# Cross-attention and routed experts on one core: value products split in two banks, the last batch's routing chain reordered, weights loaded before rows

### What is the reference?

```python
def attn(x, ctx):                      # x (4, 512, 128), ctx (4, 77, 128), 16 heads of 8
    qry = (x @ w_q + b_q).reshape(B, S, H, d)
    key, val = jnp.split(ctx @ w_kv + b_kv, 2, axis=-1)          # each to (B, Z, H, d)
    logits = jnp.einsum('bshd,bzhd->bhsz', qry, key)
    logits = logits - jnp.triu(jnp.ones((S, Z))) * 1e12
    out = jnp.einsum('bhsz,bzhd->bshd', jax.nn.softmax(logits, axis=-1), val).reshape(B, S, F)
    return out @ w_out + b_out

def ffn(x):                            # 8 experts of width 176, 2 per token, and a shared one
    scores = jax.nn.softmax(x @ gate_w.T, axis=-1)
    _, idx = lax.top_k(scores + gate_b, 2)
    rw = scores at the two chosen experts, 0 elsewhere
    h = silu((x @ w1[e] + b1[e]) * (x @ w3[e] + b3[e]))          # every expert e
    y = sum over e of rw[:, e] * (h @ w2[e] + b2[e])
    z = silu((x @ sw1 + sb1) * (x @ sw3 + sb3)) @ sw2 + sb2
    return y + z

x = x + attn(layernorm(x), ctx)
x = x + ffn(layernorm(x))
```

### What does the change do?

In batch 0 the value products are made in two halves of 10: the first, into the bank `ps_m`, between the queries and the first logits, the second, into `t_bank(1)`, after the first logits. ScalarE places 13 pieces of the first half, then writes the ones, then 7 of the second half, and the last 5 after the first exponentials (before: 14, the ones, the exponentials, 11). Two idle products go, the turning of batch 0's rows moves ahead of the value projection, and the addition of epsilon for batch 1's first layer norm moves into the first tile's logits. In the steps, `residual`, `shift2` and `ties_here` of the last batch go ahead of `p_step`; `stats2_step`, `average2`, `block_counts(1)`, `router_scores`, `choose` and the chain from `slots` to `weights` go ahead of `gate`; `normalise2` goes ahead of `move_ht` on ScalarE, `rank_tokens` ahead of `down` on TensorE, and `move_y` of step 4 behind `weights`. SyncE issues the weights of pairs 0 to 9 before it waits for the rows to have been sent.

```diff
...
 XRING = 7
 CW = Z - 1 + P
 VWIN = 3 * HD
-EARLY_PIECES = 14
+EARLY_PIECES = 20
 NLIST = 8
 NLS = NLIST // 2
 FIRST_LATE = 2 * NLS
...
                     skip_runtime_bounds_check_because="a count of at most 8 comparisons that hold")
                 return rows, second
 
-            def load_pair(s, rows, second):
+            def load_weight(s, second):
+                k = s % RING
+                if s >= RING:
+                    sp.wait_ge(z_done[k], 32 * (s // RING))
+                sp.dma_start(w2_up[k][HS:P, :], w2m[HS:P, bass.ds(second * D, D)]).then_inc(blk_in[k], 16)
+
+            def load_rows(s, rows):
                 k = s % RING
                 if s >= RING:
                     sp.wait_ge(z_done[k], 32 * (s // RING))
                 for i in range(2):
                     sp.dma_start(xblk[k][:, i * ROW:(i + 1) * ROW], xs[bass.ds(rows[i], P), :]).then_inc(blk_in[k], 16)
-                sp.dma_start(w2_up[k][HS:P, :], w2m[HS:P, bass.ds(second * D, D)]).then_inc(blk_in[k], 16)
 
             sp.wait_ge(tab_ready, 1)
             found = [fetch(s) for s in range(NLS)]
+            for s in range(NLS):
+                load_weight(s, found[s][1])
             sp.wait_ge(sent[0], 16 * 2 * NT * 2)
             for s in range(NLS):
-                load_pair(s, *found[s])
+                load_rows(s, found[s][0])
             sp.wait_ge(tab_ready, 2)
             found = [fetch(s) for s in range(NLS, FIRST_LATE)]
+            for s in range(NLS, FIRST_LATE):
+                load_weight(s, found[s - NLS][1])
             sp.wait_ge(sent[1], 16 * 2 * NT)
             for s in range(NLS, FIRST_LATE):
-                load_pair(s, *found[s - NLS])
+                load_rows(s, found[s - NLS][0])
 
             sp.wait_ge(frow_ready, 1)
             _, rows = nc.values_load_multi_w_load_instructions(
...
                 sp.dma_start(xs[bass.ds(rows[e], P), :], fill[e * P:(e + 1) * P, :]).then_inc(fill_in, 16)
             sp.wait_ge(tab_ready, 3)
             found = [fetch(s) for s in range(FIRST_LATE, FIRST_LATE + LATE_AHEAD)]
+            for s in range(FIRST_LATE, FIRST_LATE + LATE_AHEAD):
+                load_weight(s, found[s - FIRST_LATE][1])
             sp.wait_ge(dead_in, 16)
             sp.wait_ge(fill_in, 16 * E)
             sp.wait_ge(sent[2], 16 * 2 * NT)
-            for s in range(FIRST_LATE, NSB):
-                load_pair(s, *(found[s - FIRST_LATE] if s < FIRST_LATE + LATE_AHEAD else fetch(s)))
+            for s in range(FIRST_LATE, FIRST_LATE + LATE_AHEAD):
+                load_rows(s, found[s - FIRST_LATE][0])
+            for s in range(FIRST_LATE + LATE_AHEAD, NSB):
+                rows, second = fetch(s)
+                load_rows(s, rows)
+                load_weight(s, second)
 
             for k in range(RING):
                 sp.wait_ge(z_done[k], 32 * len(range(k, NSB, RING)))
...
                 act.activation(v_sb[0:Z, :], ps_m[0:Z, :], ACT.Copy).then_inc(v_moved, 1)
 
             def place_first_values(pieces):
-                act.wait_ge(vw_zero, 1)
-                act.wait_ge(vw0_ps_ready, 1)
                 for c, h, _, _ in pieces:
-                    v0 = c * VWIN + (h - first_head(c)) * HD
-                    act.activation(vw4[:, 0, c, h * VC:h * VC + HD], ps_m[:, v0:v0 + HD], ACT.Copy,
+                    bank_, c0 = (ps_m[:, :], 0) if c < NZC // 2 else (t_bank(1), NZC // 2)
+                    v0 = (c - c0) * VWIN + (h - first_head(c)) * HD
+                    act.activation(vw4[:, 0, c, h * VC:h * VC + HD], bank_[:, v0:v0 + HD], ACT.Copy,
                                    scale=cst[:, C_ZM + c * HEADS + h:C_ZM + c * HEADS + h + 1]).then_inc(vw0_ready, 1)
 
             def move_xt(b):
...
             act.wait_ge(kv_in, 48)
             act.wait_ge(k_proj, 1)
             act.activation(k_f[:, :], ps_t[:, 0:B * Z], ACT.Identity, bias=bk).then_inc(k_bias, 1)
+            move_xt(0)
             values_moved()
-            move_xt(0)
             act.wait_ge(attn_in, 32)
             act.activation(ident_r[:, :], ident, ACT.Copy).then_inc(mask_ready, 1)
             act.activation(mask_r[:, :].rearrange("p (h z) -> p h z", h=GH),
                            cst[:, C_TRI:C_TRI + Z].unsqueeze(1).broadcast_to([P, GH, Z]), ACT.Copy).then_inc(mask_ready, 1)
             q_upper(0)
-            place_first_values(PIECES[0:EARLY_PIECES])
+            act.wait_ge(vw_zero, 1)
+            act.wait_ge(vw0_ps_ready, 1)
+            place_first_values([p for p in PIECES if p[0] < NZC // 2])
             act.wait_ge(vw_zero_rest, 1)
             act.activation(vw[:, :].rearrange("p (b n v) -> p b n v", b=B, v=VC)[:, :, :, HD],
                            cst[:, C_ZM:C_ZM + NZC * HEADS].unsqueeze(1).broadcast_to([P, B, NZC * HEADS]), ACT.Copy).then_inc(ones_ready, 1)
+            act.wait_ge(vw0_ps_ready, 2)
+            place_first_values([p for p in PIECES[:EARLY_PIECES] if p[0] >= NZC // 2])
             for i in range(NI + 2):
                 b, t = divmod(i, NT)
                 if 1 <= i <= NI:
...
                     move_u(j)
                 if j == 2:
                     move_x2(B - 1)
+                if j == 1:
+                    normalise2(B - 1)
                 if j >= 1:
                     move_ht(j - 1)
-                if j == 1:
-                    normalise2(B - 1)
                 if j < NSTEP:
                     tanh_step(j)
                 if j == 2:
...
                 for i in range(b * NT, (b + 1) * NT):
                     dve.wait_ge(ln1_stats, i + 1)
                     dve.bn_aggr(mv1[:, 2 * i:2 * i + 2], stats1[:, 6 * i:6 * i + 6]).then_inc(ln1_mv, 1)
+
+            def veps1_step(b):
                 dve.wait_ge(ln1_mv, (b + 1) * NT)
                 dve.tensor_scalar(veps1[:, b * NT:(b + 1) * NT],
                                   mv1[:, 2 * b * NT:2 * (b + 1) * NT].rearrange("p (t s) -> p t s", s=2)[:, :, 1], EPS, None,
...
                 dve.tensor_reduce(m, src, AX, ALU.max).then_inc(mx_ready, 1)
                 if t == 3 and b >= 1:
                     shift2(b - 1)
+                if i == 0:
+                    veps1_step(1)
                 dve.wait_ge(mx_ready, i + 1)
                 if i >= 2:
                     dve.wait_ge(pt_ps_ready, 3 * (i - 1))
...
             dve.wait_ge(x0_in, 16)
             stats1_step(0)
             ln1(0)
+            veps1_step(0)
             normalise1_first()
             dve.wait_ge(k_bias, 1)
             dve.tensor_copy(k_hi[:, :], k_f[:, :]).then_inc(k_split, 1)
...
                 if i in (1, 4):
                     stats1_step(2 if i == 1 else 3)
                     ln1(2 if i == 1 else 3)
+                    veps1_step(2 if i == 1 else 3)
                 if i >= 2 and i < NI + 1:
                     normalise(i - 2)
             normalise(NI - 1)
...
                     places(B - 2)
                     split_here(B - 2)
                     weights(B - 2)
-                if j < NSTEP:
-                    p_step(j)
-                if j == 0:
                     residual(B - 1)
                 if j == 1:
                     shift2(B - 1)
                 if j == 3:
                     ties_here(B - 1)
-                if j == 4:
-                    move_y(j - 2)
-                    slots(B - 1)
-                    places(B - 1)
-                    split_here(B - 1)
-                    weights(B - 1)
                 if j < NSTEP:
-                    gate(j)
+                    p_step(j)
                 if j == 0:
                     stats2_step(B - 1)
                     average2(B - 1)
                 if j == 1:
                     block_counts(1)
+                if j == 2:
+                    router_scores(B - 1)
+                if j == 3:
+                    choose(B - 1)
+                if j == 4:
+                    slots(B - 1)
+                    places(B - 1)
+                    split_here(B - 1)
+                    weights(B - 1)
+                    move_y(j - 2)
+                if j < NSTEP:
+                    gate(j)
+                if j == 1:
                     block_rows(1)
                 if j == 2:
-                    router_scores(B - 1)
                     router_softmax(B - 1)
                 if j == 3:
-                    choose(B - 1)
                     carry_step(B - 1)
                 if j == NSTEP + 1:
                     final(1)
...
                         last = pe.matmul(ps_lg[:, g * BANK:g * BANK + QUART], ident_r[:, :], mask_r[:, :], start=False, stop=True)
                 last.then_inc(lg_ready, 1)
 
-            def first_values():
-                pe.wait_ge(v_moved, 1)
-                pe.wait_ge(rep_in, 16)
-                for c in range(NZC):
+            def first_values(c0, dst):
+                for c in range(c0, c0 + NZC // 2):
                     w0 = D + first_head(c) * HD
```

(17 more changed lines are left out.)

### What does the profiler show before the change?

One profiled execution on the slowest core, in us unless ns is written; L12 is line 12 of the kernel. 1 busy time (PEld: TensorE's weight loads), 2 busy tenths in 40 slices (PEclk: granted clock), 3 DMA queues, 4 the chain that ended last, 5 costly groups with the idle time before them and its releaser, 6 DMA issues.

```text
span 213.9 us, 4340 instructions
## 1 busy us (share of the span) xinstructions
PE 180.6 (84%) x1367; PEld 147.6 (69%) x1367; DVE 145.7 (68%) x391; ACT 113.9 (53%) x244; POOL 117.5 (55%) x138
## 2 busy tenths in 40 slices
PE   6673999999899979976885698888899999999760
PEld 6472789898789869875774466555677777777540
DVE  5597387978758996899878578774145445555565
ACT  2409974774776475637324634445356666666500
POOL 1699840501792137722677740577777777877200
PEclk9985799999999999999999969999699999999975
DMA  5700103992200001200113413153444442111294
GB/s 153 227 3 5 10 5 51 399 390 75 76 30 23 0 5 38 66 2 0 38 54 84 119 51 96 48 139 91 120 123 112 108 107 81 53 50 49 77 354 187
DMA packets 17555, 19.76 MB, mean 92 GB/s; under 512 B 6780, under 2 KB 13948, under 8 KB 17261
## 3 DMA queue, kind: packets, MB, share of 16 engines
q1 hardware_dynamic: 14941, 14.17, 22.7%
q0 software_dynamic: 2304, 4.79, 6.5%
q10 hardware_dynamic: 288, 0.52, 0.6%
HBM read 13.52 MB, written 6.91 MB: 96 GB/s over the span
## 4 chain that ended last, share of the span: by engine, by line
PE 32%; DVE 21%; POOL 20%; issue 10%; DMA 8%; ACT 6%; SPq 1%; POOLq 1%; DVEq 0%; ACTq 0%
POOL zs L431 15%; PE ps_m L1087 9%; PE ps_t L1069 5%; DVE lg L676 4%; DVE mx L670 4%; PE ps_lg L1042 3%; PE ps_lg L1188 3%; DMA vw<-zs 3%; POOL xs L422 2%; POOL xs L424 2%; DMA vec<-vecs 2%; ACT vw L507 2%; PE ps_x L1015 2%; PE ps_x L997 2%; PE ps_m L1056 1%
## 5 line engine op out<-in xcount | busy, mean ns | idle before, releaser
L1188 PE MATMUL ps_lg<-w_up_sb,xbt 128*128 (+1 forms) x112 | 40.3, 484 | 0.0
L1087 PEld LDWEIGHTS ps_m<-vw,pt 128*128 128x128 f32 x320 | 37.6, 192 | 2.4 <-issue 1.7
L1087 PE MATMUL ps_m<-vw,pt 128*128 128x99 f32 (+1 forms) x320 | 38.5, 275 | 0.8 <-DVE x_all L685 0.8
L431 POOL DMA_INDIRECT zs<-vw,x_all x28 | 28.7, 1026 | 8.5 <-issue 8.2
L530 ACT ACTIVATE pt<-ps_t 128x512 f32<-128x512 f32 (+1 forms) x48 | 23.5, 526 | 11.7 <-PE ps_t L1069 11.4
L670 DVE TENSOR_REDUCE mx<-ps_lg 128x16 f32<-128x1232 f32 x16 | 23.0, 1437 | 9.8 <-PE ps_lg L1042 7.6
L1069 PE MATMUL ps_t<-cst,lg 128*128 128x128 f32 x160 | 24.7, 287 | 5.8 <-issue 3.3
L853 DVE TENSOR_TENSOR lg<-ps_lg,lg 128x352 f32<-128x352 f32 x28 | 14.6, 522 | 20.0 <-ACT lg L561 19.2
L522 ACT ACTIVATE lg<-lg 128x1232 f32<-128x1232 f32 x16 | 19.8, 1238 | 12.7 <-DVE lg L676 12.7
L861 DVE SCALAR_TENSOR_TENSOR h_sb<-lg 128x352 f32<-128x352 f32 x28 | 14.7, 525 | 16.2 <-ACT lg L573 15.6
L561 ACT ACTIVATE lg<-ps_lg 128x352 f32<-128x352 f32 x28 | 13.0, 463 | 23.9 <-PE ps_lg L1188 23.9
(11 more groups left out here) (186 smaller groups left out, 353.4 us busy)
## 6 DMA issues: line engine op xcount, KB each, us to landing
vw<-zs SPq DMA_DIRECT2D x4, 512.0 KB, 6.1
x_all<-xs SPq DMA_DIRECT2D x28, 66.0 KB, 2.1
w_up_sb<-w_up SPq DMA_DIRECT2D x1, 1584.0 KB, 7.0
up_last_sb<-up_last SPq DMA_DIRECT2D x1, 1584.0 KB, 10.4
pt<-xs SPq DMA_DIRECT2D x12, 66.0 KB, 1.9
x_all<-x SPq DMA_DIRECT2D x1, 768.0 KB, 6.9
w_up<-w2m SPq DMA_DIRECT2D x20, 32.0 KB, 2.1
w2a_sb<-w2a SPq DMA_DIRECT2D x1, 576.0 KB
```

Source lines behind the costliest of these rows:

```text
L431: pool.indirect_dma_start(zs, bass.IndirectOffsetOnAxis(ap=xblk[k][:, i * ROW + P:i * ROW + P + 1].bitcast(u32), axis=0), yo[k][:, i * D:( ...
L1087: last = pe.matmul(ps_m[:, o + w0:o + w1], tile_of(pt[i % 2], c), vw[:, v0 + w0:v0 + w1], start=(c == 0), stop=(c == NZC - 1))
L1188: last = pe.matmul(dst, tile_of(xbt[j % 2], i), w_up_sb[:, cols], start=True, stop=True)
```

### How long did it take before?

| | |
|---|---|
| median of three runs | 217.82 us (216.93 to 220.76) |
| profiled execution, its own time | 215.7 us |
| its span in the profile | 213.9 us |
| TensorE busy | 180.6 us (84%) |
| VectorE busy | 145.7 us (68%) |
| GpSimd busy | 117.5 us (55%) |
| ScalarE busy | 113.9 us (53%) |
| mean granted TensorE clock | 0.94 |
| chain that ended last | PE 32%, DVE 21%, POOL 20%, issue 10%, DMA 8%, ACT 6% |

### Faster or slower?

Run time went down by 2.9%.

| | before | after |
|---|---|---|
| median | 217.38 us (216.49 to 220.76, 4 runs) | 210.59 us (209.0 to 211.64, 4 runs) |
| ratio after to before | | 0.9714, 95% interval 0.9656 to 0.9771 |
| profiled execution, its own time | 215.7 us | 210.71 us |
| its span | 213.9 us | 208.7 us |
| mean granted TensorE clock of it | 0.94 | 0.949 |

On another chip the change was timed again, beside the last experiment: 213.73 us (209.26 to 215.11, 4 runs) against 216.96 us (13 runs), ratio 0.9891, interval 0.9803 to 0.9979.

A forecast was written before the change was run, and what follows sets the result against it. Two places in sequence were taken to set the end: late ScalarE at the start, then GpSimd behind the last batch's routing. The sum was 217.8 - 3.3 - 2.0 = 212.5 us, range 209.8 to 215.8.

The forecast's parts named there:

- 3.3 us from the start: First tile: value products halved, so exponentials start about when the shifted logits are ready; 3.0 to 3.5 us gained.
- 2.0 us from the last batch's routing: Last batch's scores, choice and ranking no longer wait behind gates and products; first send earlier, 2.0 us counted after delays.
- the 2% that the forecast held likeliest: Whole kernel: faster by over 2% given 0.62, within 2% 0.34, slower by over 2% 0.04.
- One small step: Start: the epsilon addition leaves the front of the first maximum, adding a few tenths of a microsecond of gain.
- The forecast that the lead lasts: From start to experts: waits run through TensorE and VectorE without transfers, so most of the 3.0 to 3.5 us is kept.
- some delay from the earlier residual and shift: Last batch's routing: the earlier shift and residual cause delays of 0.5 to 1.5 us, taking some gain back.
- The risk named in the prediction: Start: filler products gone, TensorE's clock stays low two more tiles, some 3 us each, about 218.5 us; no separate chance.
- GpSimd alone sets the time from the first send to the end: Behind the last batch's routing GpSimd is the limit; bringing the last weights forward moves the end one for one.
- The weights ahead of the rows: Loads for the pair steps: rows of pair 8 land about 1 us earlier, mostly hidden by GpSimd's backlog.

The follow-up runs named there:

- the last experiment: The change with the old order of the steps and nine idle products on TensorE ahead of turning the last batch's rows: 214.91 us, ratio to before 0.9928.

### Why was the prediction right?

The prediction was 212.5 us with a range of 209.8 to 215.8 us, as 3.3 us from the start and 2.0 us from the last batch's routing, added one behind the other. The change measured 210.59 us against 217.38 us (ratio 0.9714, interval 0.9656 to 0.9771), and 213.73 us against 216.96 us on a second chip (0.9891, 0.9803 to 0.9979). There the gain is only 1.1% by the ratio, below the 2% that the forecast held likeliest; the shorter routing chain described below stood in its trace too, and the four executions show mean clocks of 0.941 to 0.965 against 0.949 to 0.973 on the first chip.

**The main cause is two shorter waits, one at each end of the attention.** Between the two traces they are 3.44 and 2.75 us of a span 5.20 us shorter, with 1.60 us lost in between. At the start, ScalarE no longer places fourteen pieces and the ones ahead of the first exponentials: the first weighing of the values moved from 27.11 to 23.67 us. Around the expert steps, the last batch's routing no longer stands behind gates and down products: from VectorE's last instruction of `weights` for batch 2 to GpSimd's first send of batch 3 (the chain, below) it took 19.40 us in place of 22.15 us.

**The start was sized right for the trace it was read from.** 3.3 us were forecast, 3.44 us came between the traces of before and after, and 3.10 us with the start's part alone (first weighing at 24.01 us). The reason held as well: the first exponentials began at 16.43 us, when VectorE had subtracted the first maxima, and ScalarE waited 1.06 us for them where it had been 3.0 us late. That the size fitted so well is in part luck. ScalarE had waited for twenty value products, which took 3.30 us at a mean clock of 0.66; ten of them took 1.19 us at 1.00 in another trace, so by an estimate from these two some 0.9 of the 3.0 us were the clock's. With the old start under the new steps they took 4.29 us at a clock of 0.50, and the first weighing came at 29.91 us; with the new start it came at 23.54 to 25.39 us in eight traces. Other pairs of traces would have given 1.7 to 6.4 us.

One small step failed: a few tenths were forecast from taking the addition of epsilon out from ahead of the first maximum. It now stands between the maximum and its subtraction, which began 0.66 us after the maximum was there in place of 0.03. VectorE's addition took 0.82 us (14.22 to 15.04), beside two additions on GpSimd that ended at 15.02; later in the same trace it took 0.17 us. The shifted logits came 0.37 us earlier all the same, because the logits came 0.46 us earlier.

The forecast that the lead lasts was nearly right: with the start alone 2.56 us of it were there at batch 2's last weights, at 110.76 against 113.32 us. In the change's own trace it was 1.84 us, by the clock (below).

**The routing chain was sized right for its order, and its clock was left out.** 2.0 us were forecast by counting waits, less some delay from the earlier residual and shift. The delay came, 0.59 us: the first pair's step on TensorE began 4.99 us behind batch 2's last weights in place of 4.40. In all, 2.75 us came between the traces of before and after. In five traces with the new order the chain took 19.40 to 19.57 us; in the old order with TensorE kept busy through its wait by nine idle products it took 21.64 us at a full clock, in one trace. So some 2.1 us are the order's. In the three traces of the old order without these products it took 22.15, 23.38 and 23.41 us, and in each TensorE's granted clock fell to a mean of 0.50 to 0.57 over 4 us ahead of the last batch's ranking, behind little work and a wait of 1.5 to 2.2 us for VectorE's block counts. So 0.5 to 1.8 us more go with the clock. None of the five traces of the new order shows a fall in that stretch. There TensorE no longer waits for the block counts, which is the likely reason, since the clock stayed up as well in both traces with that wait filled by idle products; but in the change's trace it still waits 1.38 us just ahead. The Trainium skill (TensorE: Matmul & The Clock Gate, section "What's actually happening") has the array clock at 1.2 or 2.4 GHz by how busy the engine has been; the rows agree: products of one shape took 1.88 us at a granted clock near 0.5 and 1.06 us at 1.00.

**The clock adds chance on both sides.** The risk named in the prediction, that without the filler products TensorE stays at its lower level for two more tiles at the start, did not come with the change: its clock was 0.50 from 15 to 20 us and 0.97 from 20 to 25 us, against 0.50 and 0.56 before. It came with the old start: with the change less its start the clock was 0.50 from 15 to 25 us. But the change's own trace lost 1.60 us at 74 to 78 us, where the clock was 0.61 behind the same wait of 1.50 us that left it at 1.00 in the trace of before. The Trainium skill (TensorE: Matmul & The Clock Gate, section "What's actually happening") has the monitor that sets the clock running freely, not restarted with the kernel, so that equal work can meet it at another phase; this pair of windows agrees. In a fit of the 93 executions of the nine kernels for which single clocks are known (one level for each kernel, one slope for all), 0.01 of mean clock goes with 1.67 us, and at a clock of 0.95 before takes 215.3 and the change 212.4 us, with 1.1 us of scatter: 2.9 us apart, where 5.3 were forecast. The medians of their clocks are 0.933 and 0.949, which by that slope are 2.7 us more. Whether the change raises the mean clock in every place, or only in the two where traces show it, stays open.

**That GpSimd alone sets the time from the first send to the end was wrong as put.** The prediction had every microsecond there go over one for one. The first send came 4.59 us earlier and the last scatter 5.06 us, so it held for this change. But with 2.03 us of work added between the sends and the scatters, the stretch from the first send to the last scatter grew only from 62.51 to 63.25 us in the profiled execution; the times (210.02 to 217.75 us, 10 runs) are too wide to tell. GpSimd can scatter a pair in 2.53 us, the pair steps take 2.76 us; a scatter that falls into VectorE's gate (its product of two tiles, once per step) takes 1.20 us in place of 0.96 and so holds GpSimd at the steps' pace, with its lead or lag kept. Slipping out of that place, as it did there, it catches up. So the end is set by the steps and GpSimd together, and one for one holds only while GpSimd stays in step.

**The weights ahead of the rows brought nothing that can be measured**, as forecast: without them the kernel took 210.93 us, and the chain 19.55 us against 19.40 to 19.57 with them. TensorE's wait of 1.18 us for the first pair's weights goes away with them, but a wait of 1.38 us for VectorE stands in its place.

### What carries over to other kernels?

Where one engine has small work that is needed late (here 25 copies and a row of ones) ahead of work that is needed now, cut it at the point where its input is ready and put the halves into the waits; the gain is read from the difference between when the next input was ready and when it was taken. Where a short chain of one unit runs through the steps of another, look for what it stands behind in each engine's program order, and sum the waits, not the instructions. Ask at each wait of TensorE what the clock did behind it in several traces: a wait of 1.5 us can cost nothing or 1.6 us, so a difference below that in one pair of traces says little. And where a small operation leaves one wait, look at what it now stands ahead of: the addition of epsilon only changed its place on the path.

### What had not been expected of the hardware

GpSimd's scatters fell into step with VectorE. In the change's trace, from 162.92 us on, one scatter of each pair is long, and all but one of the long ones start 0.16 or 0.17 us behind the start of a gate (timeline of the change):

```profile
173.93 0.52 DVE L883 SCALAR_TENSOR_TENSOR h_sb<-lg 128x352 f32<-128x352 f32 x1 [0.56 <-ACT lg L587]
174.09 1.19 POOL L446 DMA_INDIRECT zs<-vw,x_all  x1 [0.30 <-issue]
...
175.59 0.96 POOL L446 DMA_INDIRECT zs<-vw,x_all  x1 [0.30 <-issue]
...
176.69 0.52 DVE L883 SCALAR_TENSOR_TENSOR h_sb<-lg 128x352 f32<-128x352 f32 x1 [0.56 <-ACT lg L587]
176.85 1.20 POOL L446 DMA_INDIRECT zs<-vw,x_all  x1 [0.30 <-issue]
```

The gate reads two tiles in SBUF. The Trainium skill (SBUF — State Buffer, section "SBUF: two separate sides") says that such an operation of VectorE and one of GpSimd that reads SBUF share a pair of ports under a lock, and that whichever comes second waits. The rows agree in kind: 0.16 us behind the gate's start a scatter takes 0.23 us longer than 0.96, where the gate still had 0.36 us to run. At three other distances in the same trace, 0.05, 0.21 and 0.32 us, it takes 0.35, 0.19 and 0.07 us longer, where the gate had 0.48, 0.32 and 0.21 us left: each time what was left less 0.13 or 0.14 us. With two more operations on GpSimd, one scatter started 0.04 us behind a gate's start and took 0.96 us; there it was the gate that was longer, 0.59 us in place of 0.53. No run here took the gate's second SBUF input away, so that the ports are the cause was not shown.

VectorE and GpSimd meet at the start too: in three traces of the new start VectorE's addition of epsilon took 0.82, 0.38 and 0.27 us, in place of 0.17 later on, and ended 0.02 to 0.04 us after the two additions that GpSimd ran beside it. What holds it was not tested either.
